# Casts and pair sums given to GpSimd's DMA queue in a fused attention and soft mixture-of-experts layer on 8 cores

**Profile.** One profiled execution on the slowest core, in us unless ns is written; L12 is line 12 of the kernel. 1 busy time (PEld: TensorE's weight loads), 2 busy tenths in 40 slices (PEclk: granted clock), 3 DMA queues, 4 the chain that ended last, 5 costly groups with the idle time before them and its releaser, 6 DMA issues.

```text
span 165.8 us, 2867 instructions; the slowest of 8 cores (165.2 to 165.8 us)
## 1 busy us (share of the span) xinstructions
PE 160.7 (97%) x1026; PEld 119.7 (72%) x1026; DVE 142.2 (86%) x247; ACT 140.4 (85%) x160; POOL 12.6 (8%) x19
## 2 busy tenths in 40 slices
PE   6999999999899999999999999999999999999993
PEld 6988887655455558578887658667866858898993
DVE  1799999997998999998997899799899999994314
ACT  3279989999999999999998989989998899999000
POOL 4232003504130000000000000000000000000000
DMA  4894470000007800000000330000001500000002
GB/s 136 258 284 147 113 144 0 0 0 6 0 0 198 302 10 2 0 0 0 0 4 0 121 132 4 0 2 0 4 0 32 221 0 4 0 0 4 2 0 63
DMA packets 5293, 9.09 MB, mean 55 GB/s; under 512 B 416, under 2 KB 3232, under 8 KB 4768
## 3 DMA queue, kind: packets, MB, share of 16 engines
q1 hardware_dynamic: 5280, 8.91, 17.6%
HBM read 8.65 MB, written 0.26 MB: 54 GB/s over the span
## 4 chain that ended last, share of the span: by engine, by line
PE 85%; ACT 7%; DVE 4%; POOL 2%; issue 1%; POOLq 0%; DVEq 0%; ACTq 0%
PE ring L276 15%; PE ring L277 14%; PE ring L278 13%; PE pvb L384 8%; PE ring L461 6%; PE ring L468 4%; PE pvb L461 2%; PE ring L330 2%; PE ring L370 2%; PE bank L416 2%; PE bank L403 2%; PE ring L336 2%; PE bank L404 2%; PE ring L332 2%; PE bank L405 2%; ACT stackT L505 2%
## 5 line engine op out<-in xcount | busy, mean ns | idle before, releaser
L576 ACT ACTIVATE E<-ring 128x1024 f32<-128x1024 f32 x56 | 56.3, 1035 | 3.5 <-PE ring L278 2.9
L767 DVE SCALAR_TENSOR_TENSOR acc<-E,acc 128x1024 f32<-128x1024 f32 x48 | 58.2, 1220 | 1.2 <-ACT E L576 0.5
L276 PE MATMUL ring<-phi_h,xT_h 128*128 128x512 f32 x112 | 46.0, 411 | 0.0
L277 PE MATMUL ring<-phi_l,xT_h 128*128 128x512 f32 x112 | 43.8, 391 | 0.0
L278 PE MATMUL ring<-phi_h,xT_l 128*128 128x512 f32 x112 | 43.8, 391 | 0.0
L569 ACT ACTIVATE probs<-ring 128x1024 f32<-128x1024 f32 x32 | 31.5, 1042 | 1.6 <-PE pvb L384 0.8
L276 PEld LDWEIGHTS ring<-phi_h,xT_h 128*128 128x128 f32 x112 | 21.0, 188 | 10.3 <-ACT E L576 3.8
L278 PEld LDWEIGHTS ring<-phi_h,xT_l 128*128 128x128 f32 x112 | 21.0, 188 | 4.6
L277 PEld LDWEIGHTS ring<-phi_l,xT_h 128*128 128x128 f32 x112 | 21.1, 188 | 3.6
L384 PE MATMUL pvb<-probs,V 128*32 128x512 f32 x128 | 16.6, 601 | 0.0
L927 POOL TENSOR_TENSOR rstd<-rstd,minus_half 128x4 f32<-128x4 f32 x8 | 10.7, 1341 | 33.4 <-DVE rstd L669 33.4
(11 more groups left out here) (127 smaller groups left out, 217.8 us busy)
## 6 DMA issues: line engine op xcount, KB each, us to landing
W_sb<-W SPq DMA_DIRECT2D x4, 1024.0 KB, 6.8
W_sb<-x_rest SPq DMA_DIRECT2D x7, 256.0 KB, 8.7
acc<-phi SPq DMA_DIRECT2D x4, 256.0 KB, 6.4
y<-b SPq DMA_DIRECT2D x4, 256.0 KB, 6.5
x<-x_own SPq DMA_DIRECT2D x1, 256.0 KB, 2.9
out<-x SPq DMA_DIRECT2D x4, 64.0 KB, 1.6
work<-wq_t SPq DMA_DIRECT2D x1, 192.0 KB, 4.1
wp<-wp_t SPq DMA_DIRECT2D x1, 64.0 KB, 8.4
```

Of the source, the lines that this page charges most:

```text
L276: nc.tensor.matmul(dst, st_h, mv_h, start=True, stop=False)
L277: nc.tensor.matmul(dst, st_h, mv_l, start=False, stop=False)
L576: nc.scalar.activation(E[:, d % E_RING, :], src, ACT.Exp).then_inc(ring_read, 1)
L767: nc.vector.scalar_tensor_tensor(out=dst, in0=E[:, d % E_RING, :], scalar=MOST, in1=dst, op0=ALU.min, op1=ALU.add).then_inc(sum_out, 1)
```

**Old kernel.**

| | us |
|---|---|
| median of the runs before | 167.62 |
| the profiled execution's own time | 167.56 |
| span of the slowest core (others 165.2 to 165.7) | 165.8 |
| TensorE (PE) busy | 160.7 (97%) |
| VectorE (DVE) busy | 142.2 (86%) |
| ScalarE (ACT) busy | 140.4 (85%) |
| GpSimd (POOL) busy | 12.6 (8%) |
| TensorE's granted clock, every core | 1.0 |
| chain that ended last | PE 85%, ACT 7%, DVE 4%, POOL 2% |

**Computes.**

```python
x = L0_attn_x                                   # (8, 512, 128)
xn = _layernorm(x)
x + attn(xn, w_qkv, w_proj) + ffn(xn, phi, W, b)

# attn: 16 heads of 8
q, k = _rms_norm(q), _rms_norm(k)
attn = softmax(einsum('bhnd,bhmd->bhnm', q, k) * scale, axis=-1)
y = einsum('bhnm,bhmd->bhnd', attn, v)
y = y - sum(y * Vn, -1) * Vn                    # Vn = v / |v|
out @ w_proj.T

# ffn: 64 experts x 32 slots = 2048 columns
logits   = einsum('bmd,dnp->bmnp', x, phi)
dispatch = softmax(logits, axis=0)              # over the samples b
combine  = softmax(logits.reshape(b, m, n*p), axis=-1)
slots = einsum('bmd,bmnp->bnpd', x, dispatch)
y     = einsum('bnpd,nde->bnpe', slots, W) + b
out   = einsum('bnpd,bmnp->bmd', y, combine)
```

**Modification.**

- Dispatch: for halves 0 to 5 of the eight, the second Exp of ScalarE (the one that wrote `disp_h`) is gone. GpSimd's DMA queue makes `disp_h` from the full weights in `acc` by a casting transfer, and `dispatch_low` waits for that transfer. Halves 6 and 7 are as before.
- Ratios: six pairs of D steps (15 and 16, 22 and 23, 29 and 30, 36 and 37, 43 and 44, 50 and 51) are added to each other by an accumulating transfer on GpSimd's DMA queue, and VectorE adds the sum to `acc` once instead of twice.
- The ring `E` between ScalarE's Exp and VectorE's sum has six places instead of four.
- The core's own normalized tokens: VectorE does two of the four tiles as before; of the other two it subtracts the mean before the inverse deviation is there, and ScalarE scales them.
- The warm-up of TensorE has 12 matmuls instead of 15, and the order of the steps is another on every engine.

```diff
-WARM_UP = 15
+WARM_UP = 12
+CAST = 6
+ON_DVE = 2
-RING_SLOTS, E_RING, PROBS_RING, W_RING = 3, 4, 4, 2
+RING_SLOTS, E_RING, PROBS_RING, W_RING = 3, 6, 4, 2
...
 PE_TEXT = """
-    ... D15 pv6 A15 A16 D16 D17 D18 D19 pv7 D20 D21 D22 A17 D23 D24 Y0 D25 D26 slots0 D27 D28 D29 D30 D31 D32 A18 A19
-    y0 pv8 A20 A21 Y1 D33 D34 D35 A22 A23 pv9 D36 D37 D38 maxT D39 D40 maxB ...
+    ... D14 D15 A15 A16 pv6 D16 D17 D18 D19 Y0 D20 D21 D22 D23 pv7 A17 A18 D24 D25 D26 D27 D28 D29 maxT D30 D31 D32 slots0
+    A19 A20 A21 pv8 y0 pv9 A22 A23 maxB D33 D34 ...
 ACT_TEXT = """
-    ... A16 D16 D17 disp0 D18 D19 D20 D21 D22 A17 D23 disp1 D24 ...
+    ... A16 D16 disp0 D17 D18 D19 D20 D21 D22 D23 A17 A18 D24 D25 yT1 D26 disp1 D27 ...
 DVE_TEXT = """
-    ... D14 max4 D15 max5 D16 D17 D18 D19 D20 D21 max6 D22 Y0 low0 low1 max7 D23 D24 slots0 ...
+    ... D14 own D17 D18 Y0 pair15 D19 D20 D21 max5 low0 max6 D24 max7 D25 pair22 D26 maxT low1 D27 slots0 ...
 POOL_TEXT = """
     stats0 stats1 stats2 stats3 stats4 stats5 stats6 stats7
+    pair15 cast0 pair22 cast1 cast2 pair29 pair36 cast3 pair43 cast4 pair50 cast5
...
+            def scale_tokens():
+                act.wait_ge(rstd_out, 1)
+                for t in range(ON_DVE, TT):
+                    act.wait_ge(centred, t - ON_DVE + 1)
+                    nc.scalar.activation(xn[:, t, :], xn[:, t, :], ACT.Copy, scale=rstd[:, 0, t:t + 1]).then_inc(own_scaled, 1)
...
             def dispatch(i):
...
-                if c > 0:
+                if i >= CAST:
                     act.wait_ge(bank_filled, BANKS["slots", c - 1] + 1)
-                nc.scalar.activation(disp_h[:, 2 * tp:2 * tp + 2, :], part, ACT.Exp, scale=-1.0).then_inc(disp_high, 1)
+                    nc.scalar.activation(disp_h[:, 2 * tp:2 * tp + 2, :], part, ACT.Exp, scale=-1.0).then_inc(disp_high, 1)
                 nc.scalar.activation(part, part, ACT.Exp, scale=-1.0).then_inc(disp_full, 1)
...
+            def cast_dispatch(i):
...
+                gp.wait_ge(disp_full, i + 1)
...
+                gp.dma_start(disp_h[:, t, :], acc[:, c % 2, t, :]).then_inc(cast_out[i], 16)
+
+            def join_pair(d):
+                gp.wait_ge(ring_read, RING["D", d + 1] + 1)
+                gp.dma_start(E[:, d % E_RING, :], E[:, (d + 1) % E_RING, :], accum_op=ALU.add).then_inc(pair_in[d], 16)
```

More of the change, by code:

```diff
@@ L57, in diff_of @@
     return c, j, tp
-def diff_at(c, j, tp):
-    return c * OTHERS * TT // 2 + (2 * j + tp if c == 0 else tp * OTHERS + j)
 PE_TEXT = """
[L73 to L78, removed]
+    xT0 L0 qkv0 qkv1 L1 qkv2 qkv3 L2 L3 xT1 L4 xT2 L5 D0 L6 D1 stackT0 stackT1 D2 stackT2 L7 xT3 stackT3 A0 A1 D3 D4
@@ new lines @@
+    A2 A3 xT4 pv0 D5 D6 xT5 A4 A5 pv1 A6 D7 pv2 A7 A8 xT6 D8 pv3 A9 A10 D9 D10 xT7 pv4 A11 A12 D11 D12 pv5 A13 A14 D13
+    D14 D15 A15 A16 pv6 D16 D17 D18 D19 Y0 D20 D21 D22 D23 pv7 A17 A18 D24 D25 D26 D27 D28 D29 maxT D30 D31 D32 slots0
+    A19 A20 A21 pv8 y0 pv9 A22 A23 maxB D33 D34 D35 D36 D37 pv10 pv11 A24 A25 D38 D39 D40 D41 A26 A27 slots1 D42 D43
+    D44 D45 D46 A28 A29 pv12 y1 pv13 A30 A31 Y1 D47 D48 D49 D50 Y2 D51 D52 D53 pv14 pv15 D54 Y3 D55 slots2 C0 C1 y2 C2
+    AOT C3 slots3 C4 y3 C5 proj C6 C7
@@ L79 @@
 """
 ACT_TEXT = """
[L81 to L85, removed]
@@ L86 @@
-    comb3
+    phi0 norm0 wqh xT0 phi1 L0 qkv0 qkv1 phi2 phi3 qkv2 qkv3 L1 L2 xT1 rmsS L3 values L4 L5 xT2 D0 L6 D1 stackT0
+    stackT1 D2 stackT2 L7 xT3 A0 A1 D3 stackT3 D4 xT4 A2 A3 D5 D6 A4 xT5 A5 A6 D7 A7 A8 D8 xT6 A9 yT0 A10 D9 D10 xT7
+    A11 A12 D11 D12 own A13 A14 D13 D14 D15 A15 A16 D16 disp0 D17 D18 D19 D20 D21 D22 D23 A17 A18 D24 D25 yT1 D26
+    disp1 D27 D28 D29 D30 disp2 D31 D32 A19 A20 A21 A22 squares A23 D33 D34 disp3 D35 D36 D37 A24 A25 D38 D39 D40 D41
+    disp4 A26 yT2 A27 D42 D43 D44 D45 D46 A28 A29 A30 A31 D47 disp5 D48 D49 D50 D51 D52 D53 yT3 D54 comb0 D55 disp6
@@ L87 @@
+    comb1 disp7 comb2 comb3
 """
 DVE_TEXT = """
[L89 to L92, removed]
@@ L93 @@
-    low3 D38 maxB sub0 D39 D40 sub1 slots1 D41 D42 D43 D44 D45 D46 D47 y1 low4 Y2 sub2 sub3 D48 D49 D50 D51 low5 D52
-    Y3 D53 D54 D55 slots2 fin y2 low6 AOT low7 slots3 y3 proj out
+    stats0 centre phi0 norm0 wq xT0 stats1 phi1 stats2 norm1 phi2 norm2 diff1 rmsA diff2 stats3 xT1 rmsB phi3 rmsC
+    split0 xT2 split1 norm3 diff3 stats4 stats5 xT3 norm4 diff4 stats6 norm5 xT4 diff5 D0 D1 norm6 D2 stats7 xT5 diff6
+    D3 norm7 max1 diff7 xT6 D4 D5 max2 xT7 D6 D7 max3 D8 D9 D10 max4 D11 D12 D13 D14 own D17 D18 Y0 pair15 D19 D20 D21
@@ L95 @@
+    max5 low0 max6 D24 max7 D25 pair22 D26 maxT low1 D27 slots0 D28 y0 maxB D31 D32 pair29 D33 D34 vnorm low2 sub0 D35
+    low3 D38 D39 pair36 sub1 D40 D41 slots1 y1 D42 D45 sub2 Y1 D46 pair43 D47 D48 D49 Y2 D52 D53 low4 pair50 Y3 low5
+    D54 D55 slots2 fin y2 low6 AOT low7 sub3 slots3 y3 proj out
 """
 POOL_TEXT = """
-    stats0 stats1 stats2 stats3 stats4 stats5 stats6 stats7
+    stats0 stats1 stats2 stats3 stats4 stats5 stats6 stats7 pair15 cast0 pair22 cast1 cast2 pair29 pair36 cast3 pair43
@@ L98 @@
+    cast4 pair50 cast5
 """
@@ L111 @@
 PE_PLAN, ACT_PLAN, DVE_PLAN, POOL_PLAN = parsed(PE_TEXT), parsed(ACT_TEXT), parsed(DVE_TEXT), parsed(POOL_TEXT)
+SUMS = [s for s in DVE_PLAN if s[0] in ("D", "pair")]
+ADDED = {}
+for k, (name, d) in enumerate(SUMS):
+    ADDED[d] = k + 1
+    if name == "pair":
+        ADDED[d + 1] = k + 1
+ADDED_IN = {(c, tp): sorted({ADDED[d] for d in range(N_D) if diff_of(d)[0::2] == (c, tp)}) for c in range(CH) for tp in range(2)}
 RING = {s: k for k, s in enumerate(s for s in PE_PLAN if s[0] in ("L", "A", "D"))}
@@ L208, in program @@
         bank_read, stats_out, aggr_out, norm_out = sem("bank_read"), sem("stats_out"), sem("aggr_out"), sem("norm_out")
-        eps_out = sem("eps_out")
+        eps_out, centred, own_scaled = sem("eps_out"), sem("centred"), sem("own_scaled")
+        cast_out = [sem(f"cast_out{i}") for i in range(CAST)]
+        pair_in = {d: sem(f"pair_in{d}") for name, d in DVE_PLAN if name == "pair"}
         half_T, first_low = sem("half_T"), sem("first_low")
@@ L297, in tokens_T @@
                 for t in range(TT):
-                    if n == 0:
+                    if n == 0 and t < ON_DVE:
                         pe.wait_ge(norm_out, t + 1)
+                    if n == 0 and t >= ON_DVE:
+                        pe.wait_ge(own_scaled, t - ON_DVE + 1)
                     src = xn[:, t, :] if n == 0 else dx[:, n % 2, t, :]
@@ L574, in ratios @@
                 if d >= E_RING:
-                    act.wait_ge(sum_out, d - E_RING + 1)
+                    act.wait_ge(sum_out, ADDED[d - E_RING])
                 nc.scalar.activation(E[:, d % E_RING, :], src, ACT.Exp).then_inc(ring_read, 1)
@@ L579, in dispatch @@
                 c, tp = divmod(i, 2)
-                act.wait_ge(sum_out, diff_at(c, OTHERS - 1, tp) + 1)
+                act.wait_ge(sum_out, ADDED_IN[c, tp][-1])
                 if i == 0:
@@ L623, in _ @@
                     phi_high(n)
+                if name == "norm":
+                    scale_tokens()
                 if name == "wqh":
@@ L669, in token_stats, with centre_tokens @@
                 nc.vector.tensor_scalar(rstd[:, n, :], mean_var[:, n, :, 1], LN_EPS, None, ALU.add).then_inc(eps_out, 1)
+            def centre_tokens():
+                dve.wait_ge(aggr_out, TT)
+                for t in range(ON_DVE, TT):
+                    nc.vector.tensor_scalar(xn[:, t, :], x[:, t, :], mean_var[:, 0, t, 0:1], None, ALU.subtract).then_inc(centred, 1)
             def normed_tokens():
                 dve.wait_ge(rstd_out, 1)
-                for t in range(TT):
+                for t in range(ON_DVE):
                     nc.vector.tensor_scalar(xn[:, t, :], x[:, t, :], mean_var[:, 0, t, 0:1], rstd[:, 0, t:t + 1],
@@ L687, in difference @@
                 if n == 1:
-                    dve.wait_ge(norm_out, TT)
+                    dve.wait_ge(norm_out, ON_DVE)
+                    dve.wait_ge(own_scaled, TT - ON_DVE)
                 if n > 2:
@@ L764, in add_ratios @@
                 else:
-                    dve.wait_ge(sum_out, diff_at(c, j - 1, tp) + 1)
-                    dve.wait_ge(ring_read, RING[step] + 1)
+                    dve.wait_ge(sum_out, max(k for k in ADDED_IN[c, tp] if k < ADDED[d]))
+                    if step[0] == "pair":
+                        dve.wait_ge(pair_in[d], 16)
+                    else:
+                        dve.wait_ge(ring_read, RING[step] + 1)
                     nc.vector.scalar_tensor_tensor(out=dst, in0=E[:, d % E_RING, :], scalar=MOST, in1=dst,
@@ L771, in take_heads @@
                 hg = step[1]
+                if hg == 0:
+                    dve.wait_ge(xnl_out, 1)
                 src = bank_full(step)
@@ L811, in dispatch_low @@
                 t = slice(2 * tp, 2 * tp + 2)
-                dve.wait_ge(disp_full, i + 1)
+                if i < CAST:
+                    dve.wait_ge(cast_out[i], 16)
+                else:
```

(21 more changed lines are left out.)

**Forecast.** The prediction took TensorE to bound the kernel where the change acts. From 167.6 us it subtracted 0.8 us for the start and 0.8 us for the new order, giving 166.0 us, between 164.2 and 169.0 us.

**Effect.** New time over old: 1.1175, so slower.

| | before | after |
|---|---|---|
| median of all executions, us | 177.9 (4 executions) | 187.33 (4 executions) |
| span of the slowest core in the profiled execution, us | 165.8 | 185.5 |
| cores at a mean clock near 1.0 in that execution, and their spans | 8: 165.2 to 165.8 | 4: 165.3 to 167.9 |
| cores at a mean clock of 0.834 or 0.835, and their spans | none | 4: 185.3 to 185.5 |
| PE, DVE, ACT busy on the slowest core, us | 160.7, 142.2, 140.4 | 181.0, 135.7, 137.7 |

The kernel became slower: the ratio is 1.1175, with a 95% interval of 1.1127 to 1.1223. One thing has to be known to read it: of the kernel before, only the executions with every core at full clock stand in the ratio (167.62 us; two further ones took 188.2 us), while the changed kernel had none of that kind in four.

What follows compares the result with a forecast made beforehand.

Steps and rivals of the forecast that it cites:

- the three dropped warm-up matmuls: At the kernel's start: six fewer matmul records (1.3 us) on TensorE, part of transposes coming about 0.8 us earlier.
- TensorE bounds the kernel: Between 75 and 90 us TensorE starts a matmul every 0.217 us without idle time, while VectorE and ScalarE have spare time.
- the 13.7 us taken from ScalarE (six Exps) and VectorE (six sums): Behind 60 us: 6.4 us of Exps and 7.3 us of sums removed, nearly all of it off the path.
- The 0.8 us at the start: At the start: fewer warm-up records and two tiles on ScalarE bring the transposes about 0.8 us earlier.
- The 0.8 us from the better order: In the middle: TensorE waits 2 us in all, of which the new order may recover 0.8 us.
- The strongest way to slower: On GpSimd's queue: twelve transfers take 8 us each, TensorE waits some 2 us at each of three slots steps; 172 us.

**Why the prediction was wrong.**

The forecast was 166.0 us, between 164.2 and 169.0 us. The measured time, 187.33 us, is far outside, and slower by over 2% had been given 0.14.

**The main cause is TensorE's granted clock, through the shorter warm-up (12 dummy matmuls instead of 15).** The step of the prediction that failed: it counted every matmul at the clock of the trace before, 1.0 on all cores, named no way to another clock, and entered the three dropped warm-up matmuls as pure gain. In the changed kernel one to three pairs of cores (such as 2 and 3) are low in every execution, which means a mean clock near 0.83; in the profiled one they fall to 0.81 at about 13 us and stay there to about 176 us, and such a core takes 185.5 us where one at full clock takes 165.3 us. The kernel before meets this clock too, in two of its four executions beside the changed kernel (188.2 us). The change makes it frequent. Each of the following pairs of counts comes from one chip:

- The kernel before with the whole new start (12 warm-up matmuls, and two of the core's own token tiles scaled by ScalarE) took 188.0 us and had 16 of 36 pairs low, the unchanged kernel 2 of 44.
- The changed kernel with the old start put back took 170.5 us and had 1 of 24 pairs low, against 10 of 24 as it was.
- On another chip 12 warm-up matmuls alone made 49 of 52 pairs low, the unchanged kernel had 36 of 68, and the two tiles on ScalarE alone 9 of 24.
- On a third chip the changed kernel with 15 warm-up matmuls instead of 12 had 5 of 28 pairs low, the unchanged kernel 15 of 44.

Why fewer warm-up matmuls do this was not found: with 12 of them and a wait of 1 to 2 us behind them only 2 of 28 pairs were low.

**That TensorE bounds the kernel was right**, and it is why the clock counts in full: on a low core, from 14 to 40 us, VectorE and ScalarE have idle time (23.8 and 23.6 us busy of 26) while TensorE has none, and nothing can hide its pace. A slip in the arithmetic changed nothing: six matmuls at one per 0.217 us make 1.30 us for a D step (one other sample's logits for half of the tokens and 512 columns), not 1.35 us.

**That the 13.7 us taken from ScalarE (six Exps) and VectorE (six sums) lie off the path was right.** VectorE's busy time fell by 6.5 us and ScalarE's by 2.7 us on the slowest core, by 7.3 and about 4.4 us on core 0, which kept its clock; yet cores at full clock took 165.3 to 167.9 us against 165.2 to 165.8 us before.

**The 0.8 us at the start was too large.** The first matmul after the start (of L0, the core's own logits) began 0.28 us earlier in the mean of the eight cores (8.02 against 8.30 us), after transposes that began 0.42 us earlier (6.83 against 7.25 us). The sum had used the rows of core 5, which was the latest of all before, with its first transpose at 7.79 us and L0 at 8.74 us; on that core they came at 6.77 and 8.19 us after the change.

**The 0.8 us from the better order did not come; a wait came instead.** The new order was to recover 0.8 us of the short waits of TensorE in the middle of the kernel. For the transfers on GpSimd's queue (casts that write `disp_h`, and pair sums that add the ratios of two D steps) 4 us had been assumed; casts into an empty queue took 3.2 and 3.3 us on core 0 and pair sums 4.5 to 4.7 us. But one pair sum took 9.2 us, behind a cast in the queue and beside the 1,024 KB load of W. GpSimd also issued it 5.4 us after its data were there, since that cast, ahead of it in GpSimd's order, had to wait for a contraction on TensorE. The late sum idled TensorE by 1.36 us on core 0. With the old start the idle time was 1.7 us on core 0, and 3 us at half clock followed. That goes with the rest of the change being 2 us slower (ratio 1.0125) even where no pair is low; a kernel without just this wait was not run.

**The strongest way to slower named the wrong mechanism.** It had the twelve transfers of the one queue take 8 us each and hold up three slots steps (TensorE's contractions over the tokens), for 172 us. Their medians were 4.6 and 5.1 us, and what held TensorE up most was one pair sum, not a slots step. With nothing at all on the queue, the changed kernel had just as many low pairs, 10 of 24, and its cores at full clock took 173.3 us or more: ScalarE then waits for the slots itself before it can write `disp_h`, which GpSimd had done for it.

**What to carry to other kernels.**

A warm-up ahead of dense matmuls on all cores is not only a cost: before trimming it, count in how many executions each core keeps its clock, on the kernel before as well, and set the length by that. Here 20 matmuls instead of 15 cost 1.2 us (168.88 us against 167.72 us, the fastest execution of the kernel before on that chip) and had no low pair in 24, on a chip where the kernel before took 188 us in 9 of 11 executions. In a queue that one engine fills in a fixed order, a transfer that is ready should not stand behind one that still waits, nor be left to meet a large load. And an order of work that counts on the handover is worse than the old one without it: 173.3 us or more at full clock, against 165.8 us.

**What the runs showed of the hardware.**

- The clock falls in pairs of cores, to 0.81, and which pair it is changes from one execution to the next. It came back at about 176 us (0.98 from 176 to 180 us on core 2, with TensorE still busy all the time); what brought it back is not shown.
- Chips differ: the unchanged kernel had 2 of 44, 36 of 68 and 15 of 44 pairs low on three of them.
- TensorE's idle time has a price beyond itself on some cores: after 1.7 us of idle time within 4 us, 3 us at 0.50 followed on one core; after 0.9 us on another, and after 2.4 us on a third, none.
- On core 0, a casting transfer of 512 KB within SBUF took 3.2 and 3.3 us from an empty queue and 5.3 to 5.4 us when issued some 0.55 us behind an accumulating one. An accumulating one took 4.5 to 4.7 us, and 9.2 us behind a cast and beside a 1,024 KB load.
